# Gathered rows as the stationary operand in layer 1 of a graph network with routed experts

### What is the reference?

```python
msg = h[edge_src] + relvectors[edge_rel]              # h = layernorm(x), 16 relations
red = segment_sum(msg, edge_dst, num_segments=6250)
x   = x + gru_cell(red, h, w_ih, w_hh, b_ih, b_hh)    # r, z, n gates
x   = x + moe_ffn(layernorm(x))                       # 4 experts, top 2, and a shared one
# layer 2: out = segment_sum(xt[src], dst) / (deg + 1), then 8 experts, top 2
```

### What does the change do?

In layer 1 the four 128-column pieces of a chunk's rows (and its 16 columns of types) become the stationary operand and the one-hot tile the moving one, so the sums come out turned: features on partitions, the group's 512 nodes along the bank. Banks 6 and 7 (sums) and 5 (counts) collect all four windows of a group; they are zeroed once a group, and `evacuate1`, `red4`, the count transposes and the `unscale` products are gone. The low half of the table is no longer multiplied by 2048 (high and low now go into the same sum), so ScalarE's scaled copies go too, in the building of both tables; relation vectors are scaled by 2048 instead, and the sums by 1/2048 when they are read. Degrees come from four one-column products of the counts with ones. Cut to its core:

```diff
-                    def low():
-                        for half, lo, k in halves(w):
-                            act.wait_ge(s_r1, 2 * g + half + 1)
-                            nc.scalar.activation(part_[:, lo:lo + k, D:2 * D], rest_[:, half, 0:k, :], ACT.Copy,
-                                                 scale=SCALE).then_inc(s_lo, 1)
...
+                nc.vector.tensor_scalar(relvec[:, :], relvec[:, :], SCALE, None, ALU.mult)
...
-                    hot = hots[:, ds(hot0 + s * P, P)]
-                    last = nc.tensor.matmul(sums[:, :], hot, ring_rows[:, ds(row0 + s * PARTS * D, PARTS * D)],
-                                            start=False, stop=False, skip_group_check=True)
-                    if q.with_types:
-                        last = nc.tensor.matmul(counts, hot, types[:, ds(type0 + s * RELS, RELS)],
-                                                start=False, stop=False, skip_group_check=True)
+                    last = products(hots[:, ds(hot0 + s * P, P)], lambda o, k: ring_rows[:, ds(row0 + s * PARTS * D + o, k)],
+                                    type0 + s * RELS if q.with_types else None)
                 last.then_inc(q.used, 1)
...
+        def pe_turned_windows(pe, q, g, i):
+            t = first_window(g) + i
+            only = isinstance(g, int) and g == 0
+            where = slice(i * P, (i + 1) * P)
+            types = typehot[:, :, :].rearrange("p s d -> p (s d)")
+            def begin():
+                if i == 0:
+                    for acc in (bank[6][:, :], bank[7][:, :], bank[5][0:RELS, :]):
+                        zero_product(pe, acc, True)
+            def products(hot, row, type_at):
+                for c in range(C):
+                    for part_ in range(PARTS):
+                        nc.tensor.matmul(bank[6 + c][:, where], row(part_ * D + c * P, P), hot, start=False, stop=False,
+                                         skip_group_check=True)
+                return nc.tensor.matmul(bank[5][0:RELS, where], types[:, ds(type_at, RELS)], hot, start=False, stop=False,
+                                        skip_group_check=True)
+            def end():
+                if i == GW - 1 or only:
+                    zero_product(pe, bank[5][0:RELS, 0:RELS], False).then_inc(q.done, 1)
+            pe_window(pe, q, t, begin, products, end)
...
-            back = 1 if q.with_types else GW
...
-            pe.wait_ge(q1.evacuated, first_window(g) + w)
-            for i in range(w):
-                last = nc.tensor.transpose(bank[2][0:RELS, i * P:(i + 1) * P], red4[:, i, D:D + RELS], ident[:, :])
-            last.then_inc(S["ct_ps"], 1)
-            for c in range(C):
-                for i in range(w):
-                    nc.tensor.matmul(bank[3 + c][:, i * P:(i + 1) * P], red4[:, i, c * P:(c + 1) * P], unscale[:, :],
-                                     start=i == 0, stop=False, skip_group_check=True)
             pe.wait_ge(S["ct_sb"], g + 1)
             for c in range(C):
-                last = nc.tensor.matmul(bank[3 + c][:, 0:n], relvec[:, c * P:(c + 1) * P], ctT[:, 0:n],
+                last = nc.tensor.matmul(bank[6 + c][:, 0:n], relvec[:, c * P:(c + 1) * P], ctT[:, 0:n],
                                         start=False, stop=True, skip_group_check=True)
             last.then_inc(S["redT_ps"], 1)
+            for i in range(w):
+                last = nc.tensor.matmul(bank[4][:, i:i + 1], ctT[:, i * P:(i + 1) * P], ones[0:RELS, 0:1],
+                                        start=i == 0, stop=i == w - 1, skip_group_check=True)
+            last.then_inc(S["deg_ps"], 1)
...
-        def evacuate1(dve, g, i):
-            t = first_window(g) + i
-            acc = BANKS1[i] if not (isinstance(t, int) and t == 0) else BANKS1[GW - 1]
-            if not (isinstance(g, int) and g == 0):
-                dve.wait_ge(S["redT_ps"], g)
-            dve.wait_ge(q1.done, t + 1)
-            sums, counts = acc
-            nc.vector.tensor_copy(red4[:, i, D:D + RELS], counts)
-            sum_chain[0].begin(t)
-            sum_chain[0].link(nc.vector.tensor_scalar(red4[:, i, 0:D], sums[:, D:2 * D], 1.0 / SCALE, None, ALU.mult))
-            nc.vector.tensor_tensor(red4[:, i, 0:D], red4[:, i, 0:D], sums[:, 0:D], ALU.add).then_inc(q1.evacuated, 1)
```

More of the change, by code:

```diff
@@ L95, in program @@
         eps_scaled = sb("eps_scaled", [P, 1], F32)
-        unscale = sb("unscale", [P, P], F32)
         zeros = sb("zeros", [P, D], F32)
@@ L220, in program @@
         part = sb("part", [P, GW, PARTS * D], F16, layer0)
-        rest = sb("rest", [P, 2, 2, D], F32, layer0)
         def wt(name, shape):
@@ L275, in program @@
         is_high, is_low = (sb(f"is_{n}", [G_ROWS, 1], F32, setup) for n in ("high", "low"))
-        turns = [(stats, mean_var, stdev, rstd, h4, part, rest),
+        turns = [(stats, mean_var, stdev, rstd, h4, part),
                  (sb("stats_b", [P, GW, 6], F32, setup), sb("mean_var_b", [P, GW, 2], F32, setup),
                   sb("stdev_b", [P, GW], F32, setup), sb("rstd_b", [P, GW], F32, setup),
-                  h4_in, sb("part_b", [P, GW, PARTS * D], F16, setup),
-                  sb("rest_b", [P, 2, 2, D], F32, setup))]
+                  h4_in, sb("part_b", [P, GW, PARTS * D], F16, setup))]
         def table1_groups(eng, stages):
@@ L313, in program @@
         s_hi = sem("s_hi")
-        s_r1 = sem("s_r1")
         s_lo = sem("s_lo")
@@ L367, in _ @@
                 nc.gpsimd.memset(eps[:, :], EPS).then_inc(consts_ready, 1)
-                nc.gpsimd.memset(unscale[:, :], 0.0).then_inc(iotas, 1)
                 pool.wait_ge(consts_ready, 4)
-                pool.wait_ge(iotas, 8)
-                nc.gpsimd.affine_select(out=unscale[:, :], in_=unscale[:, :], compare_op=ALU.not_equal, fill=1.0 / SCALE,
-                                        base=0, pattern=[[-1, P]], channel_multiplier=1)
+                pool.wait_ge(iotas, 7)
                 nc.gpsimd.affine_select(out=ident[:, :], in_=ident[:, :], compare_op=ALU.not_equal, fill=1.0,
@@ L415, in stages @@
                 def stages(g, w, buffers):
-                    _, mean_var_, stdev_, _, h4_, part_, rest_ = buffers
+                    _, mean_var_, stdev_, _, h4_, part_ = buffers
                     def high():
@@ L423, in high @@
                                                  ACT.Copy).then_inc(s_hi, 1)
-                    def low():
-                        for half, lo, k in halves(w):
-                            act.wait_ge(s_r1, 2 * g + half + 1)
-                            nc.scalar.activation(part_[:, lo:lo + k, D:2 * D], rest_[:, half, 0:k, :], ACT.Copy,
-                                                 scale=SCALE).then_inc(s_lo, 1)
-                    return [lambda: ln_sqrt(act, s_var, s_std, g, w, mean_var_, stdev_, True), high, low]
+                    return [lambda: ln_sqrt(act, s_var, s_std, g, w, mean_var_, stdev_, True), high]
                 act.wait_ge(loads_done, 16 * n)
@@ L448, in _ @@
                 act.sem_inc(s_lo, TURN_CREDIT)
+                act.sem_inc(s_hi, TURN_CREDIT)
                 table1_groups(act, stages)
@@ L616, in stages @@
                 def stages(g, w, buffers):
-                    stats_, mean_var_, stdev_, rstd_, h4_, part_, rest_ = buffers
+                    stats_, mean_var_, stdev_, rstd_, h4_, part_ = buffers
                     def variance():
@@ L627, in normalise @@
                         nc.vector.tensor_scalar(ln_rstd[:, ds(g * GW, w)], rstd_[:, 0:w], 1.0 / SCALE, None, ALU.mult)
-                        dve.wait_ge(s_lo, TURN_CREDIT + 2 * g - 2)
+                        dve.wait_ge(s_hi, TURN_CREDIT + 2 * g - 2)
                         ln_apply(g * GW, w, h4_, mean_var_, rstd_).then_inc(s_h, 1)
@@ L633, in first_rest @@
                         for half, lo, k in halves(w):
[L634 to L637, removed]
+                            dve.wait_ge(s_hi, TURN_CREDIT + 2 * g + half + 1)
+                            nc.vector.tensor_tensor(part_[:, lo:lo + k, D:2 * D], h4_[:, lo:lo + k, :],
+                                                    part_[:, lo:lo + k, 0:D], ALU.subtract).then_inc(s_lo, 1)
                     return [variance, normalise, first_rest]
@@ L764, in dve_onehots_of, with pe_window @@
                 block_onehots(j)
-        def pe_window(pe, q, t, acc):
+        def pe_window(pe, q, t, begin, products, end):
             first = window_first(pe, t)
             blocks = pe.value_load(windows[0:1, ds(t + NT, 1)], min_val=1, max_val=PASS + 1)
-            ring_rows, hots, types = (ring_[:, :, :].rearrange("p s d -> p (s d)") for ring_ in (rows, onehot, typehot))
-            sums, counts = acc
-            nc.tensor.matmul(sums[:, :], zlhs, zrhs[:, :], start=True, stop=False, skip_group_check=True)
-            if q.with_types:
-                nc.tensor.matmul(counts, zlhs, zrhs[:, 0:RELS], start=True, stop=False, skip_group_check=True)
```

(106 more changed lines are left out.)

### What does the profiler show before the change?

The page is one execution under the profiler, slowest core; times in us unless marked ns, Lnnn a source line. Parts: engine busy times, 40 slices in busy tenths (PEclk is TensorE's granted clock), DMA queues, the critical chain, the costliest instruction groups (busy, mean ns, idle before and its releaser), DMA issues. The chain is left out here.

```text
span 4208.1 us, 51175 instructions
## 1 busy us (share of the span) xinstructions
PE 2467.6 (59%) x12252; PEld 1673.5 (40%) x12253; DVE 1579.8 (38%) x4082; ACT 778.1 (18%) x1371; POOL 1843.4 (44%) x2042
## 2 busy tenths in 40 slices
PE   1234455655656666666623344555456659999993
PEld 0012232333334344344400011223233349999993
DVE  6312222333333343333421123333345445545545
ACT  2100011111212222222200000000000115445441
POOL 0464644434333332332066666665556424444441
PEclk8555566776767777777755555666677769999996
DMA  4332222212111111111032323332223222222215
GB/s 130 94 90 67 85 65 66 60 50 63 51 56 40 46 55 40 50 45 40 11 105 84 91 83 95 90 90 85 80 81 89 77 69 69 63 62 64 62 42 198
DMA packets 157877, 303.64 MB, mean 72 GB/s; under 512 B 47333, under 2 KB 91784, under 8 KB 157720
## 3 DMA queue, kind: packets, MB, share of 16 engines
q0 software_dynamic: 85984, 234.74, 19.0%
q1 hardware_dynamic: 40876, 36.11, 2.9%
q10 hardware_dynamic: 30860, 31.40, 2.2%
HBM read 261.73 MB, written 40.39 MB: 72 GB/s over the span
## 5 line engine op out<-in xcount | busy, mean ns | idle before, releaser
L728 POOL DMA_INDIRECT rows<-table,srcT x1568 | 1539.9, 982 | 1589.6 <-PE bank L791 839.3
L788 PE MATMUL bank<-rows,onehot 128*128 x1952 | 749.0, 501 | 789.5 <-issue 567.5
L754 DVE SCALAR_TENSOR_TENSOR onehot<-iota_row,tbase,dstT 128x512 f16 x488 | 366.5, 752 | 1233.9 <-issue 813.7
L788 PEld LDWEIGHTS bank<-rows,onehot 128*128 x1952 | 224.1, 115 | 1208.8 <-issue 1118.9
L1744 PE MATMUL bank<-xe_high,W_high 128*128 128x256 f32 x864 | 252.4, 292 | 30.5 <-DVE xe_low L1822 30.2
L1745 PE MATMUL bank<-xe_low,W_high 128*128 128x256 f32 x864 | 250.7, 290 | 0.0
L1746 PE MATMUL bank<-xe_high,W_low 128*128 128x256 f32 x864 | 250.2, 290 | 0.0
L1744 PE MATMUL bank<-W_high,hid_high 128*128 128x256 f32 x864 | 248.3, 287 | 0.0
L1794 ACT ACTIVATE hid<-bank,b 128x256 f32<-128x256 f32 x432 | 181.7, 472 | 347.4 <-PE bank L1746 347.2
L1746 PE MATMUL bank<-W_high,hid_low 128*128 128x256 f32 x864 | 243.7, 282 | 0.0
L1745 PE MATMUL bank<-W_low,hid_high 128*128 128x256 f32 x864 | 243.5, 282 | 0.0
(11 more groups left out here) (346 smaller groups left out, 3958.9 us busy)
## 6 DMA issues: line engine op xcount, KB each, us to landing
rows<-table,srcT POOLq DMA_INDIRECT x1568
W<-in_L_ffn_W_dram SPq DMA_DIRECT2D x14, 1024.0 KB
y<-results ACTq DMA_DIRECT2D x12, 1024.0 KB, 9.5
x_res<-in_x_dram SPq DMA_DIRECT2D x1, 6144.0 KB, 42.5
table<-part ACTq DMA_DIRECT2D x12, 512.0 KB
normal<-xn ACTq DMA_DIRECT2D x12, 512.0 KB
out_dram<-x_res SPq DMA_DIRECT2D x12, 512.0 KB
table<-part SPq DMA_DIRECT2D x6, 512.0 KB, 2.9
```

Of the source, the lines that this page charges most:

```text
L728: nc.gpsimd.indirect_dma_start(out=rows[:, k % (M * U), :], out_offset=None, in_=q.table, in_offset=bass.IndirectOffsetOnAxis(srcT[:, k:k ...
L754: last = nc.vector.scalar_tensor_tensor(onehot[:, ds(slot, U), :], iota_row[:, :].unsqueeze(1).to_broadcast([P, U, P]), base, dstT[:, ds(k ...
L788: last = nc.tensor.matmul(sums[:, :], hot, ring_rows[:, ds(row0 + s * PARTS * D, PARTS * D)], start=False, stop=False, skip_group_check=True)
```

### What were the times without the change?

| | us |
|---|---|
| time, median of 3 runs (lowest, highest) | 4202.84 (4191.98, 4218.44) |
| the profiled execution: time, span | 4209.67, 4208.1 |
| busy: TensorE products, TensorE weight loads | 2467.6, 1673.5 |
| busy: VectorE, ScalarE, GpSimd | 1579.8, 778.1, 1843.4 |
| in 1100 to 1400 us (inside layer 1's gathers): TensorE products, weight loads | 180.77, 113.14 |
| the same stretch: VectorE, ScalarE, GpSimd | 105.31, 55.19, 105.36 |

### Faster or slower?

Slower: a run takes 0.84% more time than it did.

| | us |
|---|---|
| before, median of 14 runs (lowest, highest) | 4210.88 (4183.25, 4225.07) |
| after, median of 14 runs (lowest, highest) | 4241.38 (4210.44, 4263.45) |
| ratio after to before, 95% interval | 1.0084 (1.006 to 1.0109) |
| profiled execution after: time, span | 4247.73, 4246.1 |

The change made the kernel 0.8% slower; 4165 us was forecast. The last group's dense work begins at 2062.5 us instead of 2022.6 us (the last turn of `h4_in`), and 2183.6 instead of 2185.4 us remain from there: all of the loss lies in layer 1. Its start came at 325.0 instead of 319.1 us, so 34 us came up over twelve groups. Half of them, 16.5 us, came up in the first stretch from one turn of h to the next, where the first four windows are gathered (38 blocks by the trace; the later groups have 26 down to 12); the other eleven stretches are 1.5 us longer each in the mean.

A forecast was written before the change was run, and what follows sets the result against it. No engine was taken as full in layer 1's gather stage: a group is a serial chain of about 140 us. Terms -6.3 + 3.4 = -2.9 us a group, times 12 about -35 us, gave 4165 us, range 4085 to 4290.

The forecast's parts named there:

- Forty instructions make a block about 3.6 us instead of 1.95: Layer 1's gather windows: at 0.07 us an instruction, forty instead of sixteen make a block of four chunks 1.7 us longer.
- Longer windows hide mostly behind the refills of the gather ring and cost 3.4 us a group: Layer 1's gathers: refills start one block late, showing 1.7 us in perhaps two of four windows, 3.4 us a group.
- The head of a group's dense work gains 4.3 us: Layer 1, count transposes to first GRU product: of 8.1 us only the relation product, about 3.8 us, stays.
- the sum: Layer 1, per group: gains of 6.3 us against 3.4 us for longer windows, -2.9 us; times 12 about -35 us.
- The missing evacuations gain 2 us: Layer 1's windows: evacuations of about 1 us each leave VectorE, perhaps two of four on the path, 2 us a group.

### Why was the prediction wrong?

The main cause of the 0.8% loss is TensorE's longer gather window (its products for 128 destination nodes): a chunk of 128 edges went from two loads and products to five of each, with an address instruction for nearly every pair, and a window of four blocks from about 7 to 14 us. Splitting the old kernel's 512-column product into four, and nothing else (the split kernel, below), made it 0.81% slower (4223.0 against 4193.9 us), as much as the whole change (0.84%). Shorter windows make the changed kernel faster than the kernel before: with the products of the rows' low halves left out it took 4146.0 against 4193.9 us, and with a constant tile of zeros in the rows' place, which takes the rows' address instructions out and leaves all loads and products, 4109.6. The split old kernel gains from such a tile too (4106.6 against 4159.1 us before, on another chip), so not all of that is the change's own price. The products removed and the waits for VectorE did not pay for the longer windows.

- *Forty instructions make a block about 3.6 us instead of 1.95.* Right: 3.52 us. At the full clock a chunk takes 0.48 us where the instructions lay ready and 0.66 to 0.72 us where they had to be issued; at the half clock 0.75 us, which is TensorE's own pace, since it stays with fixed addresses.
- *Longer windows hide mostly behind the refills of the gather ring and cost 3.4 us a group.* Right in size, but not in the place. In the split kernel windows grew by 24 us a group, and 29 us (by the medians) to 34 us (by the ratio) came up in all, 2.4 to 2.8 us for each of twelve groups; in the changed kernel half of the loss fell on the first group. Between 1100 and 1400 us TensorE had waited for the gathers only 5.6 us before, by the profile. The longer windows fill its waits for ScalarE and VectorE behind each window: three large ones fell from 38.7 (three times), 21.5 and 20.6 us (twice each) to 3.3, 13.9 and 4.0 (twice each) in the split kernel.
- *The head of a group's dense work gains 4.3 us, because of the 8.1 us from the count transposes to the first GRU product only the relation product has to stay.* This is the step that failed: it gained 1.4 us. The 8.1 us were one head; the mean of groups 2 to 12 is 6.5 us. After the change it is 5.1 us, because four products with ones, which give the degrees, now stand between the relation product and the GRU and take 1.6 us; the sum had them at nothing.
- *The missing evacuations gain 2 us.* Not too much, but in another place. At the head TensorE's idle time for the last evacuation fell from 9.5 to 1.1 us, yet to 1.2 us in the split kernel too, where every evacuation is still there: the longer windows fill this wait, and taking the evacuations out returns nothing there. Putting the hand-over back into the changed kernel (VectorE's three operations behind each window, and TensorE's wait for them) cost 0.9% (1.0175 of the time before, against 1.0084), some 3 us a group, and none of it at the head (8.0 us with it, 8.1 without).
- *What ate these returns* was in no term of the sum. The turned order is slower on TensorE at equal counts: with fixed addresses in both, 0.48 against 0.25 us a chunk at the full clock, 0.75 against 0.45 at the half. At the full clock all of it lies about the types' product, whose stationary tile has 16 columns: some 150 ns ahead of it and behind it, against 55 and 28 in the old order; the rows' products start 55 to 56 ns apart in both. Windows grew by 28 us a group, and by 24 with the split alone. And the GRU products went from 17.8 to 19.3 us a group: 5.0 us of them now fall under the half clock instead of 1.3 (4.5 us or more in every run of the new layout, 1.8 or less in every run of the old). That this is because the `unscale` products no longer run ahead of them is argued, not shown.

Between the heads of the first and the last group the granted clock was full for 546 us instead of 726; this comes with the longer windows and not with the turned order, since the split kernel has 556.

That the changed kernel and the split one come out alike is thus a balance: some 4 us a group return (1 at the head, where the split kernel takes 6.1 us from the transposes to the GRU, and 3 from the hand-over) against windows 4 us longer than the split's and a GRU 1.5 us longer. How much of each is exposed was not separated. Nor was it tried to keep the types' tile from being the stationary operand, or what ScalarE's missing scaled copies are worth. The sum as written gives 4168 us, not 4165; that changes nothing.

On the 56 ns the Trainium skill, page "TensorE: Matmul & The Clock Gate", section "Back-to-back issue gap", gives the same: 128/2.4 + 2.5 ns at the full clock for an isolated product. For a stream of pairs of load and product it gives some 81 ns at 128 columns, which the rows' pairs here, each with its own load, undercut. By these two figures, as an estimate, five pairs would take 0.28 or 0.41 us a chunk; the best chunk of the changed kernel takes 0.48.

### What carries over to other kernels?

Price what a change removes by the mean over all its instances and not by one, and put every product that it adds on the same path into the sum. Idle time behind a stage can be spent once: if a longer stage is to hide in it, its removal cannot also be counted as gain (9.5 us of idle time fell to 1.2 with nothing removed). Where a loop computes addresses in registers, count instructions and not columns: four products of 128 columns cost this loop 1.6 us a block over one of 512, at the full clock. To price an operand swap, cut the old product into as many pieces first, and fix the addresses in both; look at narrow stationary tiles by themselves.

### What did the runs show of the hardware?

Register and branch instructions of VectorE and TensorE mostly take 0.03 to 0.2 us here (median 0.05 to 0.07), but 0.7 us in part of the refills. Counted in the traces of layer 1's groups, instructions over 0.5 us were 262 of 2305 on VectorE (186 us) and 126 of 3211 on TensorE (92 us) before; after, 99 of 2284 (69 us) and 249 of 5781 (176 us). They hardly occur in the first 5 us of a refill; from there to its end 24% of VectorE's were slow before. With the rows' addresses fixed TensorE had next to none (0.6 us between 330 and 1900 us). What holds the instructions up no run shows. The Trainium skill, page "Runtime: NRT & Kernel Launch", section "Instruction fetch mechanics", says that a taken branch can force a fetch of instructions by DMA. The traces speak against that for most of them: between the heads of the first and the last group the instruction queue q14 moved 64 packets before, 18 after and 18 with fixed addresses, beside 388, 348 and 112 slow instructions on the two engines.
